# Waiting once for two matmul results instead of once for each, in a windowed attention

## The diff under test

In pass 1 the first reduction of a query tile waits until the last of the tile's matmuls is done, and the second reduction has no wait of its own. In pass 2 the exponential of an even step waits until the score matmuls of the following odd step are done, and that of an odd step has no such wait of its own.

```diff
@@ run_P1, VectorE
                 for qt in range(4):
                     for j in range(nb):
-                        g_wait(p, v, (L + "F2_p1mm", (h, w, qt, j)))
+                        if j == 0:
+                            g_wait(p, v, (L + "F2_p1mm", (h, w, qt, nb - 1)))
@@ emit_P2, ScalarE
                 for ki in range(nk):
                     gg = f2slot[(h, w, ki)]
-                    g_wait(p, s, (L + "F2_p2mm", (h, w, ki)))
+                    if ki % 2 == 0:
+                        g_wait(p, s, (L + "F2_p2mm", (h, w, min(ki + 1, nk - 1))))
```

## What the kernel has to compute

```python
def local_attention(q, k, v):
    ...
    bk, bv = (look_around(bk), look_around(bv))     # own window and the one before
    ...
    sim = jnp.einsum('bhwid,bhwjd->bhwij', bq, bk)
    mask = (i < j) | (i > j + WINDOW) | (j == -1)
    sim = jnp.where(mask, -jnp.finfo(sim.dtype).max, sim)
    attn = jax.nn.softmax(sim, axis=-1)
    out = jnp.einsum('bhwij,bhwjd->bhwid', attn, bv)
x = x + _layernorm(_L0_attn_ref(_layernorm(x, axis=-1), ...), axis=-1)
x = x + _layernorm(_L0_ffn_ref(_layernorm(x, axis=-1), ...), axis=-1)
```

## Baseline

| what | value |
|---|---|
| median time | 18825.85 us (18820.31 to 18831.39, 2 runs) |
| profiled execution | 18919.31 us, span of its slowest core 18917.7 us |
| TensorE busy | 12646.6 us (67%) |
| VectorE busy | 5239.8 us (28%) |
| ScalarE busy | 6155.3 us (33%) |
| windowed attention, first layer (10076 to 11960 us) | 1884 us, TensorE busy 1405.8, VectorE 608.9, ScalarE 361.9, granted clock 0.50 |
| windowed attention, second layer (14440 to 16470 us) | 2030 us, TensorE busy 1453.3, VectorE 708.3, ScalarE 387.9, granted clock 0.51 |

### Its profile

One profiled execution on the slowest core, in us unless ns is written; L12 is line 12 of the kernel. 1 busy time (PEld: TensorE's weight loads), 2 busy tenths in 40 slices (PEclk: granted clock), 3 DMA queues, 4 the chain that ended last, 5 costly groups with the idle time before them and its releaser, 6 DMA issues.

```text
span 18917.7 us, 118719 instructions; the slowest of 8 cores (18751.0 to 18917.7 us)
## 1 busy us (share of the span) xinstructions
PE 12646.6 (67%) x32101; PEld 3096.5 (16%) x32448; DVE 5239.8 (28%) x10760; ACT 6155.3 (33%) x8472; POOL 1316.1 (7%) x2073
## 2 busy tenths in 40 slices
PE   1355889898898988833336777677633777666662
PEld 0111111111111111111111111222211111122221
DVE  1577000000000000055455331223255433222224
ACT  0000776767767667500011122221111121112120
POOL 1122000000000000000000000121200000011110
PEclk9566555555555555566565555778855555578775
DMA  8211000000000000012100000322300000122223
GB/s 105 92 45 53 1 12 1 12 12 1 12 12 1 12 1 12 18 53 67 35 20 4 3 3 3 78 73 74 76 20 13 2 3 3 25 68 68 58 65 111
DMA packets 234761, 625.86 MB, mean 33 GB/s; under 512 B 45476, under 2 KB 61446, under 8 KB 227734
## 3 DMA queue, kind: packets, MB, share of 16 engines
q0 software_dynamic: 125968, 392.23, 8.7%
q1 hardware_dynamic: 98952, 209.25, 3.4%
q10 hardware_dynamic: 9216, 16.78, 0.3%
HBM read 500.24 MB, written 201.88 MB: 37 GB/s over the span
## 4 chain that ended last, share of the span: by engine, by line
PE 49%; DVE 19%; ACT 11%; another core or an unknown queue 7%; issue 6%; DMA 5%; POOL 1%; SPq 1%; DVEq 1%; ACTq 0%; POOLq 0%
ACT psF L715 6%; PE psF L801 6%; PE psF L788 6%; PE psF L696 6%; PE psF L790 4%; PE psF L1911 4%; DMA L_w1sb<-w1bf 3%; PE psF L1866 2%; PE psF L1513 2%; PE psF L1516 2%; PE psF L1520 2%; PE psF L1531 2%; PE psF L1869 2%; DVE L_invloc L1569 2%
## 5 line engine op out<-in xcount | busy, mean ns | idle before, releaser
L825 ACT ACTIVATE attbS<-psF 128x1024 bf16<-128x1024 f32 x2048 | 2088.2, 1023 | 1021.8 <-PE psF L790 1021.1
L696 PE MATMUL psF<-hkS,hqS 64*128 64x512 bf16 x4096 | 2059.0, 605 | 424.7 <-ACT psF L715 358.1
L715 ACT ACTIVATE psF<-psF 128x1024 f32<-128x1024 f32 x2048 | 2072.6, 1012 | 227.4 <-PE psF L696 227.3
L801 PE MATMUL psF<-attbS,vpairS 128*64 128x512 bf16 x2048 | 1291.9, 631 | 148.7 <-ACT attbS L825 146.9
L804 PE MATMUL psF<-attbS,vpairS 128*64 128x512 bf16 x2048 | 1302.2, 636 | 0.0
L790 PE MATMUL psF<-hqS,hkS 64*128 64x512 bf16 x2048 | 1291.9, 631 | 0.0
L788 PE MATMUL psF<-hqS,hkS 64*128 64x512 bf16 x2048 | 1238.2, 605 | 75.7 <-DVE ybuf L851 69.7
L1866 PE MATMUL psF<-L_hb,L_w1sb 128*128 128x512 bf16 (+1 forms) x2759 | 775.7, 429 | 625.3 <-DMA L_w1sb<-w1bf 340.6
L843 DVE COPY ytmpS<-psF 128x512 f32<-128x512 f32 x64 | 44.3, 692 | 3293.0 <-PE psF L804 3293.0
L1884 ACT ACT_TABLE_LOAD x352 | 451.6, 1283 | 1459.5 <-PE psF L1869 1459.5
L1555 ACT ACTIVATE L_attf<-psF 128x512 bf16<-128x512 f32 x960 | 559.5, 596 | 1107.0 <-PE psF L1520 1037.2
(11 more groups left out here) (231 smaller groups left out, 15004.1 us busy)
## 6 DMA issues: line engine op xcount, KB each, us to landing
L_w1sb<-w1bf POOLq DMA_DIRECT2D x672, 256.0 KB, 4.0
L_finD<-scr_fA SPq DMA_DIRECT2D x128, 256.0 KB
scr_fA<-L_fm POOLq DMA_DIRECT2D x128, 256.0 KB, 3.9
L_fin<-scr_fA SPq DMA_DIRECT2D x112, 256.5 KB
w1bf<-w POOLq DMA_DIRECT2D x2, 10920.0 KB, 186.3
tm_in<-x SPq DMA_DIRECT2D x32, 512.0 KB
scr_x<-x0T POOLq DMA_DIRECT2D x64, 256.0 KB, 9.5
scr_xh<-x0T POOLq DMA_DIRECT2D x64, 256.0 KB, 3.4
```

Source lines behind the costliest of these rows:

```text
L696: ins = t.matmul(bk[:, j * 512:(j + 1) * 512], Q[64:128, qt * 128:(qt + 1) * 128], K[64:128, ks * 1024 + j * 512: ks * 1024 + (j + 1) * 51 ...
L715: cSL.inc(s.activation(bk, bk, AF.Exp, scale=0.125, accum_out=denp[hh][:, i:i + 1]), 1)
L801: t.matmul(avb[0:64, :], V[:, k2 * 128: k2 * 128 + 64], att[:, 0:512], start=(k2 == 0), stop=(k2 == 31), tile_position=(0, 0), skip_group_ ...
L825: cSL.inc(s.activation(attb[kt % 4][:, :], bk, AF.Exp, scale=0.125), 1)
```

## Measured

The edit cost 3.4% of the run time.

The changed kernel takes 19558.62 us (median of 12 runs, 19441.15 to 19687.38); the kernel before, run again beside it, takes 18868.02 us (10 runs, 18820.31 to 18974.78). The ratio is 1.0343, with a 95% interval of 1.0311 to 1.0376: 3.4% slower, some 650 us. The ratio leaves out two of the 12 runs, in which four of the eight cores were granted a lower clock (0.58 over the whole run, the others 0.60); the two medians, which hold all runs, lie 691 us apart.

A forecast was written before the change was run, and what follows sets the result against it. The prediction took pass 2 as bound by a chain through TensorE and pass 1 by VectorE's reductions. It summed 18826 + 518 + 155 to about 19,500 us and predicted 19,490 us, range 19,280 to 19,640.

The forecast's parts named there:

- a chain through TensorE: Pass 2: TensorE busy without a gap mid-window, exponentials hidden behind it; each middle pair's value matmul moves 1.10 us later.
- the term of 518 us: Pass 2: 4.32 us more in 7 windows and 2.12 in the first, over 16 heads.
- the table load of each window: Pass 2, a window's first pair: the load waits for a later score matmul and, with a hop, comes 1.63 us later.
- a loop through two engines and a bank: Pass 1: matmuls and reductions wait for each other, 1.55 us a round, 0.34 more in each of 448 pairs, 155 us.
- the two losses: Pass 2's 518 us and pass 1's 155 us, added to the starting time of 18826 us.
- The sum of 673: Whole kernel: the predicted loss in us, 518 from pass 2 plus 155 from pass 1.
- a rise of the clock: Rival, pass 2: TensorE reaching 2.4 GHz gives back up to 1,000 us, near 18,500; within 2% 0.05, faster 0.02.
- the removed waits: Both passes: the change takes away no work, only waits that cost nothing, so nothing is gained.

## Review

### Why the prediction was right

The main cause: in pass 2, waiting for two results instead of one starts the first exponential of each pair later by a whole step, and TensorE, which had issued everything that it was allowed to, stands still until that exponential is done. With this part of the change alone, the windowed attention of the two layers took 510.7 us more on one core (4150.7 against 3640.0) and the kernel 2.73% more; the part in pass 1 alone, where matmuls and reductions came to wait for each other, took 143.1 us more. The same waits with one more step of matmuls ahead of them in pass 2, and two more PSUM banks in pass 1, brought the kernel back to 1.0015 of the time before. Against a kernel with that same order and single waits, the waits then cost 171.7 us on that core instead of 654.3; the order itself gained 165.4.

- That pass 2 is a chain through TensorE, with exponentials that hide only as long as they start early: right. The middle pairs show 0.89 us of idle TensorE before the value matmul, each ended by the exponential, and such a pair takes 1.08 us longer (1.10 was forecast). The window was to grow by 4.32 us and grew by 4.25, from 24.41 to 28.66; the term of 518 us measured 510.7. One more step issued ahead, with the same three banks, closed the gap in the middle of pass 2. The Trainium skill, page "Perfetto Trace Analysis", section "Optimization Strategy", says that the same gap repeating on the engine that should be saturated can mean too little SBUF or PSUM for the next tile. The trace agrees that the gap repeats (0.89 us in each later pair of a window), but here it closed without another bank.
- That the table load of each window moves with the first exponential: right. It starts after the second step's scores, and the first value matmul waits 2.28 us instead of 0.67.
- That pass 1 turns from VectorE's pace into a loop through two engines and a bank: right. A pair of reductions took 1.52 us instead of 1.20, and the part alone lengthened the stages by 143.1 us, where 155 was predicted: the loop was sized at 1.55 us with 0.29 for the two hops, taken from pass 2, and the hops here are 0.15 from VectorE to TensorE and 0.11 back. With five banks instead of three the pair returned to 1.20 us with the wait in place: how many banks are enough depended on how late VectorE was told to start (three with a wait each, more than three with the merged one; four were not run). The Trainium skill, page "Perfetto Trace Analysis", section "Matmuls", advises that independent matmul groups rotate through PSUM banks so that the eviction of one overlaps the matmuls of the next. The trace agrees: with five banks the reductions ran without idle time, with three they waited in every pair.
- That the two losses add: right. 143.1 and 510.7 make 653.8, and the two together measured 654.3. The sum of 673 was 3% too large, and the measured ratio of 1.0343 on 18,868 us is 647 us. The forecast also started from 18,826 us, where the kernel before, run again beside the changed one, took 18,868: this error of 42 us and the 19 us too many in the sum partly cancel.
- That a rise of the clock was the strongest way to another end, and that nothing pointed to it: it stayed away. The granted clock in both stages is 0.50 before and after, in spite of the longer pauses, and in all four further runs as well; so no run shows what a rise would have given back.
- That the removed waits give nothing back: right for the time. ScalarE's busy time in the exponentials fell from 559.5 to 521.0 us, since the two of every pair now run back to back and overlap by 0.11 us, but ScalarE waits for TensorE in pass 2, and the kernel got slower.

### What to carry to other kernels

A wait on a semaphore that is already satisfied showed no cost here: two exponentials back to back took 1.09 us with a wait each and 1.08 behind one wait. Merging two waits into the later one makes the first consumer late by the distance between the two producers, and that costs wherever the producer soon needs what the consumer makes or frees. Before merging, look for the instruction with which the producing engine will wait for the consumer: in pass 2, where hop + exponential + hop is 0.89 us, the merge was hidden in the middle pairs once a value matmul and a whole step of score matmuls stood ahead of that instruction, and in a window's last pair, with only part of one value matmul ahead, 0.47 us was paid. The same look shows what to gain: putting one more step ahead (and two banks more in pass 1, whose pace did not change by them), with the single waits left as they were, took this kernel 0.9% below the time before.

### What the runs showed of the hardware

Two instructions back to back on one engine overlap: two exponentials of 0.60 us take 1.08, and two reductions of 0.69 take 1.29, since the second starts 0.11 and 0.09 us before the first has ended. One wait for both is not what brings this about: before the change, with a wait each, two exponentials back to back took 1.09, and reductions followed each other at 0.60. The hops between engines, by the matmul ends that the profile gives, were 0.11 us from a matmul's end to VectorE, 0.15 from a matmul's end to ScalarE, and 0.14 to 0.15 from either of them back to TensorE.
